# A new order of the convolution stage, and products of ones on TensorE in two routing stages

**Profiler page.** How to read it: one execution, slowest core, us unless ns; L and a number is a source line. 1 busy time by engine, 2 the same in 40 slices (tenths; PEclk the granted TensorE clock), 3 DMA queues, 4 the chain that set the end, 5 groups by cost and what they waited for, 6 DMA issues and landing times.

```text
span 566.3 us, 11081 instructions
## 1 busy us (share of the span) xinstructions
PE 441.9 (78%) x2935; PEld 379.1 (67%) x2935; DVE 277.5 (49%) x1054; ACT 289.4 (51%) x714; POOL 250.6 (44%) x263
## 2 busy tenths in 40 slices
PE   3999997375999999999702889577995398989891
PEld 2565877275999999999601557455775287877781
DVE  6965638982444444444323542544148244444440
ACT  3684667733666666666401111711136187667660
POOL 2109000454445444444277777500003367777752
PEclk9999999555999999999955779777786599999997
DMA  6900000111222222222211111690034522222220
GB/s 183 293 2 0 1 1 2 75 75 35 64 66 69 65 65 65 65 65 66 42 55 49 51 52 51 133 281 1 0 74 91 104 63 76 69 73 65 77 52 0
DMA packets 46396, 38.46 MB, mean 68 GB/s; under 512 B 7085, under 2 KB 41146, under 8 KB 46112
## 3 DMA queue, kind: packets, MB, share of 16 engines
q1 hardware_dynamic: 38928, 21.94, 14.2%
q0 software_dynamic: 7440, 16.19, 11.2%
HBM read 24.99 MB, written 13.57 MB: 68 GB/s over the span
## 4 chain that ended last, share of the span: by engine, by line
PE 53%; DMA 14%; DVE 14%; issue 8%; POOL 6%; ACT 3%; POOLq 1%; DVEq 0%; SPq 0%; ACTq 0%
PE bank L740 13%; PE bank L710 12%; PE bank L731 11%; DMA xg<-rows,src 10%; PE bank L590 4%; PE bank L724 3%; PE bank L634 3%; POOL ws L512 3%; DMA rows<-xd 2%; POOL result L544 2%; DVE stats L1086 2%; PE bank L602 1%; PE bank L647 1%; PE bank L668 1%; ACT xd L874 1%
## 5 line engine op out<-in xcount | busy, mean ns | idle before, releaser
L537 POOL DMA_INDIRECT xg<-rows,src x110 | 109.0, 991 | 96.2 <-PE bank L724 41.7
L740 PE MATMUL bank<-ws,hidden 128*128 128x128 f32 x880 | 121.9, 282 | 0.0
L731 PE MATMUL bank<-xgT,hidden 128*128 128x128 f32 x880 | 119.4, 280 | 0.2 <-ACT hidden L980 0.2
L731 PEld LDWEIGHTS bank<-xgT,hidden 128*128 128x128 f32 x880 | 110.0, 196 | 0.7 <-issue 0.7
L740 PEld LDWEIGHTS bank<-ws,hidden 128*128 128x128 f32 x880 | 107.4, 192 | 3.5
L512 POOL DMA_INDIRECT ws<-by_slot,pos_i x64 | 62.4, 975 | 29.5 <-issue 19.2
L528 POOL TENSOR_TENSOR xpad_lo<-xpad_lo,signed_id 128x576 fp32r<-128x576 f32 (+1 forms) x12 | 20.3, 1691 | 121.9 <-DVE xpad_lo L1212 121.9
L980 ACT ACTIVATE hidden<-w 128x512 f32 x110 | 70.2, 638 | 4.3 <-issue 2.6
L970 ACT ACTIVATE hidden<-bank 128x512 f32<-128x512 f32 x71 | 42.4, 597 | 45.3 <-PE bank L731 45.3
L1378 DVE TENSOR_SCALAR y<-bank,wt 128x128 f32<-128x128 f32 x71 | 24.9, 351 | 81.9 <-PE bank L740 81.9
L965 ACT ACTIVATE hidden<-bank,b_cols 128x128 f32<-128x128 f32 x156 | 44.6, 369 | 29.2 <-PE bank L731 29.1
(11 more groups left out here) (167 smaller groups left out, 666.4 us busy)
## 6 DMA issues: line engine op xcount, KB each, us to landing
w<-in_L_ffn_W SPq DMA_DIRECT2D x16, 512.0 KB, 6.0
by_slot<-y SPq DMA_DIRECT2D x71, 64.0 KB
rows<-xd SPq DMA_DIRECT2D x4, 1040.0 KB, 6.9
X<-in_x SPq DMA_DIRECT2D x8, 256.0 KB, 5.6
rows<-X SPq DMA_DIRECT2D x2, 1024.0 KB, 8.5
xg<-rows,src POOLq DMA_INDIRECT x110
ws<-by_slot,pos_i POOLq DMA_INDIRECT x64, 2.5
result<-y,to POOLq DMA_INDIRECT x39, 2.3
```

The lines of the kernel that those rows point to most:

```text
L537: pool.indirect_dma_start(out=xg[t.u][:, 0:ROWS[l]], out_offset=None, in_=rows[l], in_offset=bass.IndirectOffsetOnAxis(ap=src[t.u][:, 0:1] ...
L731: ins = pe.matmul(to_, w1_tile[t.r][:, k * P:(k + 1) * P], xgT[t.r][:, :], start=True, stop=True)
L740: ins = pe.matmul(p_y[t.r][:, 0:P], hT[t.r][:, k * P:(k + 1) * P], w2_tile[t.r][:, k, :], start=(k == 0 and not l), stop=(k == FC - 1))
```

**Old kernel.**

| what | before |
|---|---|
| median of 3 runs | 569.91 us (569.28 to 572.71) |
| the profiled execution's own time | 569.22 us |
| its span in the trace | 566.3 us |
| TensorE busy | 441.9 us (78%) |
| VectorE, ScalarE, GpSimd busy | 277.5, 289.4, 250.6 us |
| mean granted TensorE clock | 0.867 |

**Computes.**

```python
x = x + attention(_ln_c(x))                 # linear attention, 8 heads
t = t + moe_top2(_ln_t(t), Wg, W1, W2)      # 8 experts, silu, each token goes to two of them
x = x + conv3x3(_ln_c(x), kernel) + bias    # 8 groups of 16 channels, padding SAME
# the last layer, on tokens
xt = _ln_t(t)
routes = argmax(softmax(xt @ Ws + bs))
y = gelu(xt @ W1[routes] + b1[routes]) @ W2[routes] + b2[routes]
t = t + y * prob_max[:, None]
```

**Change tried.** The order of the convolution stage changes on TensorE, ScalarE and VectorE, with the order of the turns. On ScalarE the normalisation of half 0 for the last layer moves behind the root of half 1; the counts of `xn_ready` follow that order. In `invert` TensorE multiplies ones into bank 7: 4 products after the first half's counts, 16 after the rank, 4 after each group of pair products and 16 after the last. Bank 7 is free there once `co_ready` has its last count.

```diff
--- before.py
+++ after.py
@@ -62,10 +62,11 @@
     + [group for g in range(4) for group in (("OT", 0, g, "D"), ("ETV", 1, 2 * g, "A"), ("ETV", 1, 2 * g + 1, "A"))]
     + [("RT0", 0, 0, "D")] + [("OT", 1, g, "A") for g in range(4)]
     + [("RT0", 0, 1, "D")] + [("RT0", 0, g, "A") for g in (2, 3)] + [("RT0", 1, g, "A") for g in range(4)]
-    + [("CT", 0, g, "D") for g in range(3)] + [("CO", 0, 0, "D"), ("CT", 0, 3, "D")]
-    + [("CO", 0, 1, "D"), ("CO", 0, 2, "D"), ("CT", 1, 0, "D"), ("CO", 0, 3, "D")] + [("RT1", 0, g, "A") for g in range(4)]
-    + [("CT", 1, 1, "D"), ("CT", 1, 2, "D"), ("CO", 1, 0, "D"), ("RT1", 1, 0, "A"), ("CT", 1, 3, "D")]
-    + [("CO", 1, 1, "D"), ("RT1", 1, 1, "A"), ("CO", 1, 2, "D"), ("RT1", 1, 2, "A"), ("CO", 1, 3, "D"), ("RT1", 1, 3, "A")]
+    + [("CT", 0, g, "D") for g in range(4)] + [("CO", 0, 0, "D"), ("CO", 0, 1, "D")]
+    + [("CT", 1, 0, "D"), ("CT", 1, 1, "D"), ("CO", 0, 2, "D"), ("CO", 0, 3, "D")]
+    + [("RT1", 0, 0, "A"), ("RT1", 0, 1, "A"), ("CT", 1, 2, "D"), ("RT1", 0, 2, "A"), ("RT1", 0, 3, "A")]
+    + [("CT", 1, 3, "D"), ("CO", 1, 0, "D"), ("RT1", 1, 0, "A"), ("CO", 1, 1, "D")]
+    + [("RT1", 1, 1, "A"), ("CO", 1, 2, "D"), ("CO", 1, 3, "D"), ("RT1", 1, 2, "A"), ("RT1", 1, 3, "A")]
 )
 TURN = {group[:3]: n for n, group in enumerate(TURNS)}
 
@@ -284,8 +285,8 @@
 
         NORMS = {norm: n for n, norm in enumerate(
             [("attn0", 0), ("attn1", 0), ("attn", 1)] + [("ffn0", s) for s in range(HALVES)]
-            + [(f"conv{g}", 0) for g in range(4)] + [("conv0", 1), ("ffn1", 0)]
-            + [(f"conv{g}", 1) for g in range(1, 4)] + [("ffn1", 1)])}
+            + [(f"conv{g}", 0) for g in range(4)] + [("conv0", 1), ("conv1", 1), ("ffn1", 0)]
+            + [("conv2", 1), ("conv3", 1), ("ffn1", 1)])}
 
         def space(n):
 
@@ -298,6 +299,8 @@
 
             return max((i for i in NORMS.values() if i < n and space(i) == space(n)), default=None)
 
+        APPLIED = sorted(NORMS, key=lambda norm: (norm[0] == "ffn1", NORMS[norm]))
+
         def normal(stage, s):
 
             if stage.startswith("conv"):
@@ -306,7 +309,8 @@
 
         def parts_before(who, n):
 
-            return sum(len(norm_parts(who, stage)) for (stage, _), i in NORMS.items() if i < n)
+            norm, = (norm for norm, i in NORMS.items() if i == n)
+            return sum(len(norm_parts(who, stage)) for stage, _ in APPLIED[:APPLIED.index(norm)])
 
         def wait_normal(eng, stage, s, g):
             if (stage, s) not in NORMS:
@@ -669,8 +673,15 @@
                 if g == 3:
                     ins.then_inc(logits_done, 1)
 
+            def keep_busy(n):
+
+                for _ in range(n):
+                    pe.matmul(bank[7][:, :], ones[:, :], ones[:, None, :].to_broadcast([P, 4, P]), start=True, stop=True)
+
             def invert(l):
 
+                if l:
+                    pe.wait_ge(co_ready, 4 * HALVES)
 
                 def count(weights_, t, n, to_, start=False, stop=False):
 
@@ -682,11 +693,13 @@
 
                 for d in (NT, ALL, *(d for d in range(1, ALL) if d != NT)):
                     count(ones, 0, min(NT, ALL + 1 - d), d)
+                keep_busy(4)
                 pe.wait_ge(hot_ready, HALVES * (l + 1))
                 count(upper, NT, NT, NT)
                 for d in range(1, NT + 1):
                     ins = count(ones, NT, NT + 1 - d, NT + d, stop=(d == NT))
                 ins.then_inc(rank_done, 1)
+                keep_busy(16)
                 n = SLOTS[l] * ALL // 8
                 for i in range(n):
                     who = slot_maker(i)
@@ -696,6 +709,7 @@
                         ins = pe.matmul(p_inv[:, 0:COLUMNS[l]], in_slot(i)[:, u, :], in_tile[i % 2][:, u, 0:COLUMNS[l]],
                                         start=(i == u == 0), stop=(i == n - 1 and u == 7))
                     ins.then_inc(pairs_used, 1)
+                    keep_busy(4 if i < n - 1 else 16)
 
             def convolve(s, b):
 
@@ -811,35 +825,39 @@
             turn_half("CT", 0, "conv", 1)
             convolve(0, 0)
             turn_half("CT", 0, "conv", 2)
-            turn_back(0, 0)
             convolve(0, 1)
             turn_half("CT", 0, "conv", 3)
+            turn_back(0, 0)
+            convolve(0, 2)
             turn_back(0, 1)
-            convolve(0, 2)
             convolve(0, 3)
+            turn_half("CT", 1, "conv", 0)
+            turn_half("CT", 1, "conv", 1)
             turn_back(0, 2)
-            turn_half("CT", 1, "conv", 0)
             turn_back(0, 3)
-            for g in range(4):
-                turn_tokens(1, 0, g)
-            for g in range(4):
-                logits(1, 0, g)
-            turn_half("CT", 1, "conv", 1)
             convolve(1, 0)
+            turn_tokens(1, 0, 0)
+            turn_tokens(1, 0, 1)
             turn_half("CT", 1, "conv", 2)
-            turn_back(1, 0)
-            turn_tokens(1, 1, 0)
+            turn_tokens(1, 0, 2)
+            turn_tokens(1, 0, 3)
+            logits(1, 0, 0)
+            logits(1, 0, 1)
             convolve(1, 1)
             turn_half("CT", 1, "conv", 3)
+            turn_back(1, 0)
+            logits(1, 0, 2)
+            logits(1, 0, 3)
+            convolve(1, 2)
+            turn_tokens(1, 1, 0)
             turn_back(1, 1)
-            convolve(1, 2)
+            convolve(1, 3)
+            logits(1, 1, 0)
             turn_tokens(1, 1, 1)
-            logits(1, 1, 0)
-            convolve(1, 3)
             turn_back(1, 2)
             logits(1, 1, 1)
+            turn_back(1, 3)
             turn_tokens(1, 1, 2)
-            turn_back(1, 3)
             logits(1, 1, 2)
             turn_tokens(1, 1, 3)
             logits(1, 1, 3)
@@ -1039,28 +1057,29 @@
             for g in range(4):
                 prepare(0, g)
                 pad(0, g)
-                if g:
-                    take_convolved(0, g - 1)
+            take_convolved(0, 0)
+            take_convolved(0, 1)
             prepare(1, 0)
+            take_convolved(0, 2)
+            pad(1, 0)
             take_convolved(0, 3)
-            pad(1, 0)
-            turned_tokens(1, 0)
-            root("ffn1", 0)
-            normalise("ffn1", 0)
             prepare(1, 1)
             pad(1, 1)
+            root("ffn1", 0)
+            prepare(1, 2)
+            turned_tokens(1, 0, (0, 1))
+            pad(1, 2)
+            turned_tokens(1, 0, (2, 3))
             take_convolved(1, 0)
-            prepare(1, 2)
-            pad(1, 2)
-            turned_tokens(1, 1, (0,))
-            take_convolved(1, 1)
             prepare(1, 3)
             pad(1, 3)
+            take_convolved(1, 1)
+            turned_tokens(1, 1, (0,))
             take_convolved(1, 2)
-            turned_tokens(1, 1, (1,))
             take_convolved(1, 3)
-            turned_tokens(1, 1, (2, 3))
+            turned_tokens(1, 1, (1, 2, 3))
             root("ffn1", 1)
+            normalise("ffn1", 0)
             normalise("ffn1", 1)
             exp_gap(1, 0)
             exp_gap(1, 1)
@@ -1090,8 +1109,10 @@
             def variances(stage, s, eps):
 
                 n = NORMS[stage, s]
-                if last_in_space(n) is not None:
-                    v.wait_ge(xn_ready["A"], parts_before("A", last_in_space(n) + 1))
+                last = last_in_space(n)
+                if last is not None:
+                    stage_before, = (norm[0] for norm, i in NORMS.items() if i == last)
+                    v.wait_ge(xn_ready["A"], parts_before("A", last) + len(norm_parts("A", stage_before)))
                 tiles = norm_tiles(stage)
                 st, a = stats[:, space(n), tiles, :], [ln[:, space(n), i, tiles] for i in range(7)]
                 me, mo, m2e, m2o = (st[:, :, i] for i in (1, 4, 2, 5))
@@ -1436,26 +1457,25 @@
             for g in range(4):
                 prepare(0, g)
                 pad(0, g)
-                if g >= 2:
-                    add_convolved(0, g - 2)
-                    convolved_statistics(0, g - 2)
+            add_convolved(0, 0)
+            convolved_statistics(0, 0)
             prepare(1, 0)
-            add_convolved(0, 2)
-            convolved_statistics(0, 2)
+            add_convolved(0, 1)
+            convolved_statistics(0, 1)
+            prepare(1, 1)
             pad(1, 0)
-            add_convolved(0, 3)
-            convolved_statistics(0, 3)
+            pad(1, 1)
+            for b in (2, 3):
+                add_convolved(0, b)
+                convolved_statistics(0, b)
             variances("ffn1", 0, 1e-5)
             scales("ffn1", 0)
-            prepare(1, 1)
-            pad(1, 1)
+            prepare(1, 2)
+            pad(1, 2)
+            prepare(1, 3)
+            pad(1, 3)
             choices(1, 0)
-            for g in (2, 3):
-                prepare(1, g)
-                pad(1, g)
-                add_convolved(1, g - 2)
-                convolved_statistics(1, g - 2)
-            for b in (2, 3):
+            for b in range(4):
```

**After the run.** Run time went down by 3.0%.

The changed kernel takes 553.05 us (median of 4 runs, 552.31 to 556.0), and the kernel before 570.84 us beside it (4 runs). The ratio is 0.9697, with a 95% interval of 0.9647 to 0.9746. The forecast was 560.0 us, with a range from 553.0 to 566.5 us, so the measured time lies at its lowest edge. The profiled execution took 552.31 us; its span is 550.4 us and its mean granted clock 0.901.

What follows compares the result with a forecast made beforehand. It took the convolution stage, where TensorE waits for a loop through ACT and DVE, and two routing stages to matter. The order's 11 - 5 = 6 us plus 3.5 gave 9.5 us, or 560.4; it predicted 560.0 us, range 553.0 to 566.5.

Steps and rivals of the forecast that it cites:

- The first half gains about 2 us: Convolution stage, first half's four convolutions: the new order gains about 2 us, since gathers (64 at about 1.25 us) set the pace.
- The gap between the halves: Convolution stage: the second half's first convolution, begun at 369.64 us before, starts near 357 us in the new order.
- Both last normalisations stand behind the last root, and the rows are stored 4.7 us late: After the last root: 6.3 us more on ACT delay the exponential DVE needs for row weights; rows stored 4.7 us late.
- the store's wait ends last there: Second routing: the store's wait ends last, so faster pairs there bring nothing.
- In the first routing warm pairs gain 2 us: First routing: eight pair groups of 1.89 us at half clock would take about half when warm; 2 us gained.
- The trailing products give a warm start, 1.5 us: Behind the last pairs: the trailing 16 fillers let the mixture start warm, gaining 1.5 us.
- forecast of 9.5 us: Whole kernel: 6 us from the new order net of the late store, plus 3.5 us from the fillers.

**Why the prediction was right in its direction and too small in its sum.**

**The cause of the result.** The kernel is 3.0% faster (ratio 0.9697, 0.9647 to 0.9746) because of the new order of the convolution stage: with the order alone, without any product of ones, the kernel took 0.9695 (0.9656 to 0.9733) of the time before, and with the products alone, in the old order, 1.006 (1.0033 to 1.0087). From the first convolution to the end of the last the stage takes 82.5 us and took 105.6. It had been held by a loop through ScalarE. Before, a finished convolution had to be evicted by ScalarE ahead of the next group's preparation, so that each convolution waited for a loop through TensorE, ScalarE and VectorE. In the new lists the next groups are prepared and turned while a convolution runs. These lines of the old kernel's chain of waits are one turn of that loop (start us, us, what), and below them is VectorE's wait for ScalarE's root of the next group in the same turn, from the timeline:

```profile
332.08 0.69 ACT ws L950
333.31 0.62 DVE hidden L1121 x2
333.93 0.36 issue
334.29 1.10 PE bank L590 x4
335.41 0.61 ACT xpad_hi L943
336.04 0.70 DVE xpad_lo L1416
```

```profile
332.90 0.18 DVE L1111 RECIPROCAL ln<-ln 128x4 f32<-128x4 f32 x1 [5.02 <-ACT ln L864]
```

VectorE had the group's statistics 5.02 us before; ScalarE came to the root only behind the eviction at 332.08. From 332.08 to 336.79 us no convolution runs: the eviction of the finished convolution and then the application, the turn and the padding of the next group follow one another, and the array is cold after it (the first nine products of the next convolution take 4.19 us, against 2.5 at full clock). How the 17 us of closed gaps divide among the single moves was not tried, except for the late normalisation.

**"The first half gains about 2 us": missed by size, and this is the step that failed.** The prediction let the gathers of the expert outputs set the pace of the first half's four convolutions, so that little was left to gain. In the kernel before they did not set it. VectorE took up the fourth group at 324.62 us without any wait for a gather, and then stood waiting 5.02 us for ScalarE (the wait shown above). With that loop gone the first half took 34.4 us and not 42.8: its later convolutions start warm, at 7.23, 6.97 and 6.95 us, and it gained 8.4 us where 2 were forecast.

The gap between the halves was sized well. The forecast had the second half start near 357 us and not at 369.64, which leaves 10.6 us for the gap; it fell by 10.4 us, from 17.0 to 6.6. There the gathers do set the pace now (timeline of the changed kernel, VectorE and then TensorE):

```profile
344.60 0.70 DVE L1427 TENSOR_TENSOR X<-X,ws 128x512 f32<-128x512 f32 x1 [2.81 <-DMA ws<-by_slot,pos_i]
...
350.33 1.94 PE L594 MATMUL bank<-ident,ws 128*128 128x128 f32 x8 [2.79 <-DVE ws L1142]
```

VectorE waits 2.81 us for the gather of the second half's second group, and TensorE 2.79 us for VectorE's part of it.

The second half was forecast to gain 1.4 us more (14 in all at the last convolution) and gained 4.3. From there to the root 3 us were to be given back, and 2.0 were. Against the first convolution the last one ended 23.1 us earlier where 14 were forecast, and the root 21.1 us where 11 were. Of the 10.1 us missed at the root, 6.4 are the first half's, 2.9 the second half's and 1.0 those behind it, less 0.2 in the gap.

**"Both last normalisations stand behind the last root, and the rows are stored 4.7 us late": right in kind, 0.9 us too large.** From the root to the store the kernel took 3.8 us more (15.5 and 11.7). The changed kernel's timeline:

```profile
402.35 12.41 ACT L892 ACTIVATE xd<-X,ln 128x128 f32<-128x128 f32 x32
...
416.07 0.51 ACT L936 ACTIVATE lg<-lg 128x128 f32<-128x128 f32 x2
...
416.61 0.42 DVE L1187 TENSOR_REDUCE wsum<-lg 128x32 f32<-128x256 f32 x1 [2.56 <-ACT lg L936]
```

VectorE waits 2.56 us for the exponential. With half of the applications put into ScalarE's idle time between the last two evictions, and no products of ones, the way from root to store was 12.0 us and the kernel took 0.9594 (0.9528 to 0.966) of the time before. The forecast's remark that the store's wait ends last there held too: the way from the store to the first gather stayed as it was (14.0 and 13.8 us).

**"In the first routing warm pairs gain 2 us": wrong in sign.** The stretch up to the first gather lost 4.4 us. The pairs are the groups of eight products by which TensorE inverts the list of tokens. The step assumed that products of ones between the pairs bring the clock up. They did not. By the windows of the changed kernel's trace (window, its length, TensorE busy, instructions, granted clock, DMA share, GB/s):

```profile
106.70:110.00 3.30, 3.21 (x15) 0.61 0.00 0
110.00:115.00 5.00, 5.00 (x20) 0.50 0.82 341
115.00:120.00 5.00, 5.00 (x18) 0.50 0.20 85
120.00:125.00 5.00, 5.00 (x22) 0.50 0.01 3
125.00:131.20 6.20, 6.20 (x24) 0.50 0.00 0
```

From 110 to 131.2 us TensorE is busy without a break and the granted clock is 0.50, which is 1.2 GHz. A group of pairs takes 1.89 to 2.12 us and four products of ones 1.92 us, so that a cycle of 2.76 us became one of 3.29. Without the products between the pairs the cycle was 2.76 us again, with 4.1 us less from the last of TensorE's counts to the first gather. The forecast had also read that VectorE waits 0.33 us for most groups of pairs. In the timeline before it does so for two of the eight, waits 1.47 us for a third and for none of the others, 2.1 us in all; whether warm pairs would have gained them stays open, since no run had more than the first group of the first routing warm. The Trainium skill, in TensorE: Matmul & The Clock Gate, Part 1, says that the gate follows how busy TensorE has been recently, and that what is issued first runs at 1.2 GHz. The convolutions agree with it: the first nine products of the changed kernel's first one take 3.74 us and the second nine 2.47. The pairs do not: there the array stayed at 1.2 GHz for 21 us of work without a gap. What in the mixture of pairs and products keeps the clock low was not tried.

**"The trailing products give a warm start, 1.5 us": the start came, its worth is not shown.** The first transposition of the first mixture took 0.33 us and not 0.47, and from first gather to last product the stretch took 147.8 us and not 149.5, so 1.7 us less. Without products between the pairs, but with the sixteen behind them, it took 147.9 us. But in two more kernels whose first mixture started warm it took 149.5 us (half of the late normalisation moved forward) and 150.3 us (the products in the old order), where three kernels without any product took 149.2 to 150.0. The second mixture was not in the sum. Its first group of eight products takes 1.13 us and took 2.05, and it was 1.3 us shorter (118.8 and 120.1); in the other kernels with sixteen products behind the last pairs it took 120.4 to 122.0 us. So the products' gain of 3.0 us is that of one profile, and even it pays only for part of the 4.4 us in the first routing. Beside the new order the products make no difference that these runs can measure.

So the forecast of 9.5 us missed two large terms in opposite directions: the order brought 10.1 us more at the root, and the first routing 6.4 us less. The rest, 2.6 us, is small: 0.9 us at the store, 1.3 in the second mixture, 0.2 each in the first mixture and behind the store. These sum up to the 15.9 us between the two profiled spans; the medians differ by 17.8 us. That the forecast of 560.0 us came within 7 us of the 553.05 measured is in part luck: with the first routing as forecast, the kernel would have stood 6.4 us further away and below the range, by an estimate from these terms.

**What to carry to other kernels.**

Where engines run fixed lists, put what the next group needs ahead of what empties the last one, and measure the gaps of the engine that bounds the stage: here they were worth 17 us, and the warmer array that came with them 6 us. Before a stage's pace is put down to its gathers, look whether the engine that takes them in waits for them in every group. Moving a block of work on an engine off one path is worth nothing if it lands on another; look for a stretch where that engine idles for as long as the block lasts. Work put in to keep TensorE warm belongs behind the last real product ahead of a known wait, must be over before that wait is (sixteen products took 5.36 us in the changed kernel and 6.38 us in the old order, where the first transposition came 3.5 us after the first gather and not 2.7), and must not stand ahead of products that can be ready first; check in the granted clock that it warms anything at all.

**What the runs showed of the hardware.**

TensorE can be busy without a break for 21 us by its records and be held at 1.2 GHz: groups of eight 128x72 f32 products with four 128x512 bf16 products of ones between them did so in the changed kernel (110 to 131.2 us, granted clock 0.50). It was the same from 110 to 131.5 us with the products in the old order, with the same cycle of 3.29 us, and with half of the late normalisation moved forward. Sixteen products of ones in a row behind the last pairs did end at 2.4 GHz: they took 5.36 us where sixteen at full clock took 3.61, and the first transposition after them took 0.33 us and not 0.47.

The moment at which the clock falls is not the same in every execution. With only the late normalisation moved, nothing ahead of the second convolution had changed, and yet its first nine products took 2.58 us in that kernel's profile, where the granted clock was 1.00 from 320.6 to 327 us, and 4.14 us in the profile of before, where it was 0.50 from 320.6 to 327 us. In both it had been 1.00 from 314 to 320 us, and TensorE had been idle for 2.2 us in between.
